# Shorter chains of small VectorE steps: an inverse root as a quartic, statistics joined in three levels

## The diff under test

`rsqrt` keeps its first value (two instructions on the bits) and replaces nine instructions by six: the product k * y * y * v and a quartic in it, by which y is multiplied. `finish_stats` orders the join in three levels of instructions that do not depend on each other, eight instead of seven; `var` now holds the variance itself, not D times it, and without the epsilon, and the root-mean-square norm reads it as such.

```diff
@@ -123,6 +123,7 @@
 VGS = D + E0 + D
 VECTORS = 3 * D + E1
 LN_EPS, RMS_EPS = 1e-5, 1e-6
+RK, RA, RB, RC, RE = 0.7234472296003841, -1.6798958993118975, 2.224233359984267, -0.36321697204318726, 2.4628932876443637
 QSCALE = float(DK) ** -0.5
 OFF = -1e30
 
@@ -1569,22 +1570,18 @@
                          ("GT", 2), ("exp", 2), ("M", 2), ("an", 2), ("Pm", 2)):
                 dve.sem_inc(A1[n], c)
 
-            def rsqrt(y, v, t1, t2, shape_i=None):
+            def rsqrt(y, v, t1, t2):
 
 
                 yi, vi = y.bitcast(i32), v.bitcast(i32)
                 st.link(V.tensor_scalar(t1.bitcast(i32), vi, 1, None, ALU.logical_shift_right))
                 st.link(V.tensor_scalar(yi, t1.bitcast(i32), -1.0, float(0x5f3759df), ALU.mult, ALU.add))
-                st.did(V.tensor_scalar(t1, v, -0.5, None, ALU.mult))
-                st.link(V.tensor_tensor(t2, y, y, ALU.mult))
-                st.link(V.tensor_tensor(t2, t2, t1, ALU.mult))
-                st.link(V.scalar_tensor_tensor(y, t2, 1.5, y, ALU.add, ALU.mult))
-
-                st.link(V.tensor_tensor(t2, y, y, ALU.mult))
-                st.link(V.tensor_tensor(t2, t2, t1, ALU.mult))
-                st.link(V.tensor_scalar(t1, t2, 1.5, 2.5, ALU.mult, ALU.add))
-                st.link(V.tensor_tensor(t2, t2, t1, ALU.mult))
-                st.link(V.scalar_tensor_tensor(y, t2, 1.875, y, ALU.add, ALU.mult))
+                st.link(V.tensor_tensor(t1, y, y, ALU.mult))
+                st.link(V.scalar_tensor_tensor(t2, t1, RK, v, ALU.mult, ALU.mult))
+                st.link(V.scalar_tensor_tensor(t1, t2, RA, t2, ALU.add, ALU.mult))
+                st.link(V.scalar_tensor_tensor(t2, t2, RC, t1, ALU.mult, ALU.add))
+                st.link(V.scalar_tensor_tensor(t1, t1, RB, t2, ALU.add, ALU.mult))
+                st.link(V.scalar_tensor_tensor(y, t1, RE, y, ALU.add, ALU.mult))
 
             def take_stats(src, q):
                 for t in range(q * 8, q * 8 + 8):
@@ -1596,13 +1593,14 @@
                 m0, v0, m1, v1 = (stats[:, lo:hi, i] for i in (1, 2, 4, 5))
                 va, ta, tb, mn, rs, rr = (x_[:, lo:hi] for x_ in (var, tmpa, tmpb, mean, rstd, rrms))
                 st.did(V.tensor_tensor(tb, m0, m1, ALU.subtract))
-                st.did(V.tensor_tensor(ta, m0, m1, ALU.add))
-                st.link(V.tensor_tensor(va, v0, v1, ALU.add))
-                st.did(V.tensor_scalar(mn, ta, 0.5, None, ALU.mult))
-                st.link(V.tensor_tensor(tb, tb, tb, ALU.mult))
-                st.link(V.scalar_tensor_tensor(va, tb, 0.25 * D, va, ALU.mult, ALU.add))
-                st.link(V.tensor_scalar(tb, va, 1.0 / D, LN_EPS, ALU.mult, ALU.add))
-                rsqrt(rs, tb, ta, rr)
+                st.did(V.tensor_tensor(va, v0, v1, ALU.add))
+                st.link(V.tensor_tensor(ta, m0, m1, ALU.add))
+                st.did(V.scalar_tensor_tensor(tb, tb, 0.25, tb, ALU.mult, ALU.mult))
+                st.did(V.tensor_scalar(rr, va, 1.0 / D, LN_EPS, ALU.mult, ALU.add))
+                st.link(V.tensor_scalar(mn, ta, 0.5, None, ALU.mult))
+                st.did(V.tensor_tensor(ta, rr, tb, ALU.add))
+                st.link(V.scalar_tensor_tensor(va, va, 1.0 / D, tb, ALU.mult, ALU.add))
+                rsqrt(rs, ta, tb, rr)
                 if done:
                     dve.sem_inc(done, 1)
 
@@ -2208,7 +2206,7 @@
             dve.wait_ge(s_act, 2)
             st.link(V.tensor_tensor(tmpa[:, :], rstd[:, :], rstd[:, :], ALU.mult))
             st.link(V.tensor_tensor(tmpa[:, :], tmpa[:, :], var[:, :], ALU.mult))
-            st.link(V.tensor_scalar(var[:, :], tmpa[:, :], 1.0 / D, RMS_EPS, ALU.mult, ALU.add))
+            st.link(V.tensor_scalar(var[:, :], tmpa[:, :], RMS_EPS, None, ALU.add))
             rsqrt(rrms[:, :], var[:, :], tmpa[:, :], tmpb[:, :])
             for b in range(2):
                 scale_rows(b, b, "x2", "C")
```

## What the kernel has to compute

```python
def _layernorm(x, axis=-1, eps=1e-05):
    m = jnp.mean(x, axis=axis, keepdims=True)
    v = jnp.var(x, axis=axis, keepdims=True)
    return (x - m) / jnp.sqrt(v + eps)

x = L0_attn_x
xn = _layernorm(x)
s = _L0_attn_ref(xn, ...)            # softmax attention, 16 heads, relative bias
g = _silu(_L0_ffn_ref(xn, ...))      # 8 experts, 2 of them per token; ends in a layer norm over its output
x = x + s * g
xn = _layernorm(x)
s = _L1_attn_ref(xn, ...)            # root-mean-square norm of xn; attention over channels, q and k of unit norm
g = _silu(_L1_ffn_ref(xn, ...))      # 4 experts, 2 of them per token
x = x + s * g
```

## Where the time went without the edit

| | before |
|---|---|
| time, median of 3 runs | 774.43 us (773.42 to 775.61) |
| span of the profiled execution | 773.5 us |
| PE busy | 688.5 us (89%) |
| DVE busy | 543.8 us (70%), 1291 instructions |
| ACT busy | 486.2 us (63%) |
| POOL busy | 443.8 us (57%) |
| mean granted clock of TensorE | 0.971 |
| chain that ended last, by engine | PE 11%, DMA 3%, SPq 1%, DVE 1%, issue 1% |

### Profiler output for the unedited kernel

The page is one execution under the profiler, slowest core; times in us unless marked ns, Lnnn a source line. Parts: engine busy times, 40 slices in busy tenths (PEclk is TensorE's granted clock), DMA queues, the critical chain, the costliest instruction groups (busy, mean ns, idle before and its releaser), DMA issues. The chain is left out here.

```text
span 773.5 us, 17223 instructions
## 1 busy us (share of the span) xinstructions
PE 688.5 (89%) x5393; PEld 477.8 (62%) x5393; DVE 543.8 (70%) x1291; ACT 486.2 (63%) x935; POOL 443.8 (57%) x397
## 2 busy tenths in 40 slices
PE   3888887999999999789999989799899898999890
PEld 2652232333333333259999879699788687999790
DVE  6899999999999999523333386844739894543346
ACT  4774677788888888755545639479662365544351
POOL 5913456799999999864554445400006767554452
PEclk9997999999999999889999999999999999999996
DMA  7975532223332322247889877450001523788865
GB/s 221 329 201 157 180 112 70 74 87 102 85 87 80 106 78 74 84 147 227 260 259 281 257 248 223 155 150 1 3 0 39 175 75 95 227 251 240 264 202 170
DMA packets 96462, 117.46 MB, mean 152 GB/s; under 512 B 10552, under 2 KB 72296, under 8 KB 96408
## 3 DMA queue, kind: packets, MB, share of 16 engines
q1 hardware_dynamic: 88376, 100.22, 44.0%
q0 software_dynamic: 8032, 16.58, 6.2%
HBM read 82.30 MB, written 34.32 MB: 151 GB/s over the span
## 5 line engine op out<-in xcount | busy, mean ns | idle before, releaser
L808 POOL DMA_INDIRECT yg_dram<-work x135 | 132.7, 983 | 138.0 <-DVE work L2051 111.7
L1456 ACT ACTIVATE work<-wide,work 128x256 f32<-128x256 f32 (+1 forms) x324 | 130.4, 469 | 123.9 <-PE wide L1051 122.8
L1614 DVE TENSOR_REDUCE work<-wide 128x4 bf16<-128x1024 f32 x128 | 154.4, 1224 | 8.1 <-PE wide L913 7.6
L1062 PE MATMUL wide<-work 128*128 128x128 f32 x1272 | 155.0, 275 | 0.0
L1062 PEld LDWEIGHTS wide<-work 128*128 128x128 f32 x1272 | 149.0, 192 | 0.9
L1051 PE MATMUL wide<-xT,work 128*128 128x256 f32 (+1 forms) x552 | 129.8, 378 | 11.2 <-issue 7.2
L1051 PEld LDWEIGHTS wide<-xT,work 128*128 128x128 f32 x552 | 98.1, 190 | 25.3 <-issue 12.4
L770 POOL TENSOR_TENSOR work<-work,biasT 128x1024 f32<-128x1024 f32 x32 | 75.9, 2371 | 39.7 <-ACT work L1394 39.1
L770 POOL TENSOR_TENSOR yy<-yy,biasT 128x1024 f32<-128x1024 f32 x32 | 75.8, 2368 | 19.2 <-ACT yy L1394 18.6
L913 PE MATMUL wide<-biasA,turnb 128*128 128x512 bf16 x256 | 80.1, 395 | 0.0
L1401 ACT ACTIVATE yy<-yy 128x1024 f32<-128x1024 f32 x64 | 67.4, 1054 | 18.7 <-DVE yy L1924 18.6
(11 more groups left out here) (319 smaller groups left out, 1170.4 us busy)
## 6 DMA issues: line engine op xcount, KB each, us to landing
work<-in_wcat SPq DMA_DIRECT2D x73, 578.0 KB, 4.6
xg_dram<-empty SPq DMA_DIRECT2D x35, 260.0 KB, 2.8
work<-xg_dram SPq DMA_DIRECT2D x66, 130.0 KB
stk_dram<-yy SPq DMA_DIRECT2D x16, 384.0 KB, 3.4
work<-stk_dram SPq DMA_DIRECT2D x64, 96.0 KB
work<-stk_dram SPq DMA_DIRECT2D x64, 64.0 KB
yy<-yg_dram SPq DMA_DIRECT2D x8, 512.0 KB, 6.5
biasT<-ext_dram SPq DMA_DIRECT2D x8, 384.0 KB
```

The lines of the kernel that those rows point to most:

```text
L808: g.indirect_dma_start(out=yg_dram[l], out_offset=bass.IndirectOffsetOnAxis(ap=yid[v][:, s_:s_ + 1].bitcast(u32), axis=0), in_=yb[v][:, s_ ...
L1062: last = mm(YP[u][:, s_ * D:(s_ + 1) * D], hb[u][:, c, s_ * P:(s_ + 1) * P], wb[v][:, HID + c * D:HID + (c + 1) * D], start=(c == 0), stop ...
L1456: A(hb[u][:, c, 0:n * P], bank[2 + 2 * u + c // 2][:, (c % 2) * TS:(c % 2) * TS + n * P], ACT.Gelu, bias=wb[v][:, bc:bc + 1]).then_inc(m[" ...
L1614: V.tensor_reduce(nmax[:, :, 2 * place(t):2 * place(t) + 2].rearrange("p c e -> p e c"), into[:, :].rearrange("p (e c k) -> p e c k", e=2, ...
```

## Measured

The kernel needs nearly the same time, 0.34% less.

| | before | after |
|---|---|---|
| time, median | 773.92 us (14 runs, 770.43 to 775.91) | 770.75 us (14 runs, 769.53 to 773.4) |
| ratio | | 0.9966, 95% interval 0.9953 to 0.998 |
| span of the profiled execution | 773.5 us | 768.3 us |
| DVE busy | 543.8 us, 1291 instructions | 540.4 us, 1273 instructions |
| mean granted clock of TensorE | 0.971 | 0.973 |

The ratio is a gain of 2.6 us (1.5 to 3.6). The two profiled executions differ by 5.2 us, twice as much. One run of all that follow, 796.98 us at a mean granted clock of 0.948 with all roots made longer, was in a slower state; it is in the median there and in no ratio.

What follows compares the result with a forecast made beforehand. TensorE, busy 89% of the span, was taken to matter most, VectorE's steps only where somebody waits for their last one. Savings of 0.5 + 0.2 + 0.5 + 0.2 = 1.4 us gave 773.1 us, range 771.0 to 775.2.

Steps and rivals of the forecast that it cites:

- The price of a step: VectorE steps 0.20 us apart when dependent, 0.09 when not; root 0.46 us shorter, join 0.03, about 4.2 us in all.
- The start: At the kernel's start GpSimd waits for the root and all else follows: 0.5 us saved.
- the second join: The join of statistics after the first one, at the kernel's start: perhaps 0.2 us saved.
- The two joins beside layer 0's experts are hidden behind matmuls.: Joins of statistics beside layer 0's experts: matmuls cover them, so the sum has no term for them.
- Layer 1's norm: The join at 549.48 us holds ScalarE for 3.60 us and TensorE for 1.15: another 0.5 us saved.
- the key norms: Their root ends while TensorE runs fillers, then waits only 0.16 us for VectorE: 0.1 to 0.3 us saved.
- the last experts: Experts at the kernel's end, fed by DMA: they may absorb a part of the 1.4 us.
- within 0.3%: Whole kernel: time within 0.3% of before, chance 0.69.
- the one given 0.2: Whole kernel: faster by over 0.3%, chance 0.2.
- The way to the slower side: Earlier start shifts transfers, last weight loads land later, TensorE stays longer at its lower clock: 776 us; slower, chance 0.11.

## Afterwards

### Why the prediction was right in direction and short in size

**What the change gave.** The time fell by 2.6 us by the ratio (0.9966, 0.9953 to 0.998), from 773.92 to 770.75 us by the medians. The main cause is the inverse root: eight VectorE instructions, each waited for, in place of eleven with ten waits save 0.47 to 0.82 us at each of eight places, and at five of them TensorE had been waiting for what stands behind the root. Matmul by matmul, the trace gets ahead by 0.56 us at the first join, 0.73 at 461 us, 0.44 at 497, 0.45 at 552 and 0.22 at 613: 2.40 in all. With the shorter root alone 2.23 us of the 2.40 stayed; with the new join of the statistics alone the kernel took 773.7 us against 773.38, no difference.

**The price of a step was right.** The prediction reckoned steps 0.20 us apart when one waits for the other and 0.09 when not, a root 0.46 us shorter and a join 0.03. At the first join the root went from 2.05 to 1.58 us and the join from 1.06 to 1.00. The join has a level less but an instruction more, so almost nothing was left of it. In all, joins and roots became 5.0 us shorter on VectorE, for about 4.2 forecast; the rest is the steps that were held, told below.

**The start was right**: 0.5 us forecast, 0.56 measured. The 0.2 us for the second join is not settled: between 12 and 42 us the lead moved from 0.56 to 0.82, but two kernels with the same code up to there, with other roots changed later on, stood at 0.60 and at 1.41, so that chance moves this by more than the forecast.

**The step that failed: "The two joins beside layer 0's experts are hidden behind matmuls."** The prediction took them for free because TensorE is busy there. But VectorE works in order, and the copy that brings TensorE its next rows stood behind the whole join: TensorE waited 1.08 us for it at 463.26 us before the change and 0.35 after. At 497 us ScalarE, and through it TensorE, waited for the second. Together they gave 1.17 us. With the old root put back in these two alone the kernel took 772.52 us against 774.35 of before, and both jumps were gone from its trace; with the old root everywhere else it still took 772.77, 2.1 us below before, with both jumps whole. The prediction's words fit the joins at 459 and 494 us, or the two of the experts' own norm at 459 and 522; its sum has nothing for any of the three. The one at 522 us gave nothing: the lead was 1.99 us before and after it.

**A size within it**: each join was put at 0.49 us shorter. The two at 459 and 494 us became 0.72 shorter, since the old root had two float TENSOR_SCALAR steps that were held, at 0.24 and 0.37 us for 0.17, late in the time in which GpSimd issued a scatter (an indirect DMA); the new root has no float TENSOR_SCALAR.

**Layer 1's norm and the key norms were right**: 0.5 us at 552 us forecast and 0.45 measured, 0.1 to 0.3 at 613 and 0.22 measured.

**The sum** was 1.4 us, of which the last experts might absorb a part. With the missed 1.17 it would have been 2.6, which is what was measured. That they meet so closely is in part luck: the measured gain is known to 1 us either way, and traces of the same code lie up to 1.2 us apart at 456 us. Nothing was absorbed that the traces show. What the traces do show is that the last 100 us, where the experts wait for weights, differ by up to 2.6 us between the profiled executions, that of before being the slowest but for one; the 5.2 us between the two profiled executions are the change and such chance. The median after, 770.75 us, lies just under the forecast range of 771.0 to 775.2; applied to the 774.43 us from which the forecast was made, the ratio gives 771.8, inside it. The likeliest case was "within 0.3%", and at 0.34% (0.2 to 0.47) the gain came out at its edge, so that the case given 0.69 and the one given 0.2 are not told apart. The way to the slower side, an earlier start that ends in later weight loads and a lower clock, did not come about: the mean granted clock was 0.973 after and 0.971 before.

### What to carry to other kernels

A chain of small steps on an engine that works in order is paid for by whoever's work stands behind it in that engine's queue, so look at the instruction that follows the chain, and who waits for that one, before the chain is called hidden. A busy neighbour is no proof: the row to look for is a wait like the 1.08 us ahead of one matmul. Count the steps that wait for one another and the instructions both: a level less at the price of an instruction more gave 0.03 to 0.08 us, two waits and three instructions fewer 0.47 to 0.53, and 0.69 to 0.82 where steps of the old root had been held.

### What the runs showed of the hardware

**One-input float steps that start late in a scatter's issue are held to its end.** In the old root, the float TENSOR_SCALAR steps took 0.24 to 0.28 and 0.36 to 0.37 us while GpSimd ran DMA_INDIRECT (0.96 us each), in three kernels that have it, at the joins of 459 and 494 us, and 0.17 at those of 522 and 549 us, where GpSimd was idle. All of these held steps started 0.56 to 0.69 us into a DMA_INDIRECT and ended 0.02 to 0.03 us before its end. A float TENSOR_SCALAR of the old join that started 0.06 to 0.07 us into one took its 0.17 to 0.18 us (460.06 and 495.36 us of the kernel before). The two-input steps around them stayed at 0.17 to 0.19. At the key norms, on 32 columns, the same was seen, and there two-input steps took longer too, in the timeline of the kernel before:

```profile
610.16 0.96 POOL L762 DMA_INDIRECT xg_dram<-bufC,sloti  x1 [0.30 <-DVE biasT L2205]
...
610.67 0.42 DVE L1578 TENSOR_SCALAR biasT<-biasT 128x32 f32<-128x32 f32 x1
...
610.76 0.33 DVE L1579 TENSOR_TENSOR biasT<-biasT 128x32 f32<-128x32 f32 x1
...
611.38 0.26 DVE L1581 SCALAR_TENSOR_TENSOR biasT<-biasT 128x32 f32<-128x32 f32 x1
...
612.13 0.23 DVE L1585 TENSOR_SCALAR biasT<-biasT 128x32 f32<-128x32 f32 x1
```

There the first float TENSOR_SCALAR took 0.42 us and the second 0.23, a two-input step that started beside the first 0.33 and another 0.26, for 0.19, and the root took 2.57, where the other root on 32 columns took 2.28; the new root, all two-input steps but for the two on the bits, took 1.75. The Trainium skill, page "SBUF — State Buffer", section "Who interferes with whom", says that a VectorE `tensor_scalar` can enter a mode that takes the port pair shared with GpSimd for the whole instruction, the later one being blocked, and that `tensor_tensor` has no such mode but contends with GpSimd's reads when both its inputs are in SBUF. By that rule, the trace agrees for the float steps that started late in a scatter, and not for those that started at its beginning. The two integer steps on the bits, which are TENSOR_SCALAR too, stayed at 0.17 us under a scatter (459.42 us of the kernel after), but none of them started later than 0.48 us into one, so whether integer steps escape is not shown. That the scatter is the cause is read from the overlap in time; no run moved it away.

**Steps that do not wait for one another are cheaper than an instruction count tells.** At the first join they started 0.09 us apart, those with a wait 0.20 to 0.21, so that a join of eight instructions in three levels took 1.00 us and one of seven in four levels 1.06. The Trainium skill, page "VectorE: DVE Perf Modes", says in its section "The DRAIN you can't avoid" that the next operation waits for the pipeline to empty, but that one which is not held starts earlier; the 0.09 us, in steps of 0.16 to 0.17 us, agree. Its "Rules for kernel authors" advise for chained operations to "Minimize op *count*, not sems"; on these 8 to 24 columns the join, faster with an instruction more and a wait less, does not bear that out, and the measurement decides.

**A longer wait of TensorE can cost more than itself.** With eight steps more in the root at 460 us (1.68 us), TensorE waited 2.02 us in place of 0.35, the granted clock was 0.72 of full speed on average between 464 and 470 us in place of 1.00, and the trace fell back against the changed kernel by 3.29 us between 460 and 466 us. The kernel with all roots longer had the same wait and the same clock there.
